# A mixture-of-experts stage cut into 71 chunks that are planned on the chip

**Profiler page.** How to read it: one execution, slowest core, us unless ns; L and a number is a source line. 1 busy time by engine, 2 the same in 40 slices (tenths; PEclk the granted TensorE clock), 3 DMA queues, 4 the chain that set the end, 5 groups by cost and what they waited for, 6 DMA issues and landing times. The chain is left out here.

```text
span 4477.1 us, 86026 instructions
## 1 busy us (share of the span) xinstructions
PE 3956.7 (88%) x28288; PEld 2990.8 (67%) x28288; DVE 2833.6 (63%) x7786; ACT 1154.8 (26%) x1906; POOL 1935.2 (43%) x1739
## 2 busy tenths in 40 slices
PE   3759898888988888898884999999999999999998
PEld 2535555545555554555442998889898898889897
DVE  9946667667766766776663555555565555655554
ACT  4712222222222222222221221122212221212221
POOL 1223434444344444444432354545454454545444
PEclk9968878888887888888886999999999999999999
DMA  3522222232222223222321223221211213232211
GB/s 71 135 80 63 66 63 57 62 68 63 60 66 62 65 60 69 62 60 66 70 52 46 49 32 63 41 51 26 42 23 24 48 28 61 43 61 43 36 28 22
DMA packets 258226, 244.55 MB, mean 55 GB/s; under 512 B 87033, under 2 KB 226409, under 8 KB 257952
## 3 DMA queue, kind: packets, MB, share of 16 engines
q1 hardware_dynamic: 176256, 159.83, 14.9%
q0 software_dynamic: 72512, 66.55, 9.8%
q10 hardware_dynamic: 9184, 14.68, 1.0%
HBM read 144.82 MB, written 120.89 MB: 59 GB/s over the span
## 5 line engine op out<-in xcount | busy, mean ns | idle before, releaser
L1458 PE MATMUL ps_y<-wb,hT 128*128 128x256 f32 x7872 | 975.8, 286 | 0.9 <-DVE hT L45 0.9
L1458 PEld LDWEIGHTS ps_y<-wb,hT 128*128 128x128 f32 x7872 | 959.6, 194 | 1.4 <-DVE hT L45 1.3
L1443 PE MATMUL ps_h<-xT_f,wa 128*128 128x512 f32 (+1 forms) x4224 | 934.7, 380 | 2.7 <-DVE xT_f L45 2.7
L1443 PEld LDWEIGHTS ps_h<-xT_f,wa 128*128 128x128 f32 x4224 | 763.5, 189 | 148.6 <-issue 3.0
L1339 ACT ACTIVATE h_raw<-ps_h 128x512 f32<-128x512 f32 (+1 forms) x704 | 406.2, 579 | 1540.7 <-PE ps_h L1443 1519.1
L1294 POOL DMA_INDIRECT x<-token_rows,tok_in x348 | 374.9, 1077 | 913.7 <-DVE ys L1407 808.9
L861 DVE TENSOR_REDUCE nmax<-psm 128x2 f32<-128x512 f32 (+1 forms) x768 | 509.8, 686 | 402.6 <-PE psm L1047 399.7
L602 ACT ACTIVATE pt<-pse 128x1024 f32<-128x1024 f32 x384 | 388.8, 1024 | 1090.8 <-PE pse L998 1089.0
L1316 POOL DMA_INDIRECT out_rows<-ys,tok_out x328 | 533.5, 1627 | 102.7 <-issue 102.7
L654 POOL TENSOR_TENSOR rstd<-rstd,halfneg 128x2 f32<-128x2 f32 x128 | 91.5, 715 | 1083.3 <-DVE rstd L751 1082.9
L1407 DVE TENSOR_SCALAR ys<-ps_y,x 128x256 f32<-128x256 f32 x328 | 144.0, 479 | 596.0 <-PE ps_y L1458 596.0
(11 more groups left out here) (170 smaller groups left out, 4861.0 us busy)
## 6 DMA issues: line engine op xcount, KB each, us to landing
split_parts<-split SPq DMA_DIRECT2D x64, 384.0 KB
token_rows<-xa SPq DMA_DIRECT2D x64, 264.0 KB, 2.2
h<-mixed SPq DMA_DIRECT2D x128, 128.0 KB, 2.3
x<-h SPq DMA_DIRECT2D x64, 256.0 KB, 9.3
out_rows<-base SPq DMA_DIRECT2D x64, 256.0 KB, 9.8
q_st<-split_parts SPq DMA_DIRECT2D x128, 96.0 KB
k_st<-split_parts SPq DMA_DIRECT2D x128, 96.0 KB
c_in<-in_cT SPq DMA_DIRECT2D x64, 128.0 KB, 2.8
```

The costliest lines, as they stand in the source:

```text
L1443: hmm = mm(ps_h[:, fb % HB, 0:w], wa[:, p, a, kc, fb * P:(fb + 1) * P], xT[:, o, kc, 0:w], start=(kc == k == 0), stop=(kc == KC - 1 and k ...
L1458: ymm = mm(ps_y[:, t // 2, t % 2], hT[:, b, a, fb, t * P:(t + 1) * P], wb[:, p, o, fb], start=(fb == k == 0), stop=(fb == FB - 1 and k == 2))
```

**Old kernel.**

- median of the runs: 4516.65 us
- span of the profiled execution: 4477.1 us
- token mixer: 0 to 260 us
- attention and routing: 260 to 2434 us
- first h phase of the experts: 2462.5 us
- last matmul of the experts: 4458.2 us

**Computes.**

```
probs = softmax(xf @ router_w.T);  k_probs, k_idx = top_k(probs, 2), renormalised
rank  = position of the pair among the pairs of its expert, in order of tokens
keep  = rank < capacity            # 1.25 * 16384 * 2 / 8 + 1 = 5121
h     = silu(buf[e] @ w1[e])       # 256 -> 1024
out   = h @ w2[e]                  # 1024 -> 256
y     = sum over the 2 pairs of k_probs * out * keep, + x
```

**Modification.**

- Slots: each expert's list now has room for 11 chunks of 512 (5632 slots), and 512 spare slots follow. A chunk is always 512 slots, and always 71 chunks are run, which is enough for any counts. The chip counts how many chunks each expert needs (from `carry`, stored as `counts`), and makes a table `place`: for each chunk the row of its list, and the rows of its weights; if the expert is the same as in the chunk before, the weights' rows are out of range. Chunks past the last used one read the spare slots, which hold no token; the first of them is taken for a change of expert.
- Weights: they are laid out as 64 pieces of 256 KB; one piece is loaded, split and stored (512 KB) in each step of attention. In the expert stage an indirect transfer for w1 and one for w2, issued in every chunk but the last, fetch 2 MB each at a change of expert (128 rows of 16 KB) and nothing otherwise. There is one buffer for each.
- Order on GpSimd: list, tokens, w1, w2, then the adds; the adds wait for those of the chunk before.
- The gate of a chunk is picked from the 8 gate columns by a one-hot row of its expert.

The diff, cut to its core:

```
-CAPP = (CAP + P - 1) // P * P
-ROWS = E * CAPP
+CHUNK = CT * P                                  # CT = 4
+CAPP = (CAP + CHUNK - 1) // CHUNK * CHUNK
+ROWS = E * CAPP + SPARE                         # SPARE = CHUNK
+NCH = (N * TOPK + E * (CHUNK - 1)) // CHUNK
...
 attention_and_routing, SyncE
+            sp.dma_start(wraw[:, 0], wsrc[0]).then_inc(wraw_in[0], 16)
+            def keep_quarter(i, p):
+                t, q = i + (p - 1) // 4, (p - 1) % 4
+                ...
+                to = wtab[bass.ds(t, 1)].rearrange("o q (h c) -> q (o h) c", h=2)[:, :, q * WQ:(q + 1) * WQ]
+                sp.dma_start(to, wspl[:, (p - 1) % 2].bitcast(FP32)).then_inc(wq_out[(p - 1) % 2], 16)
+            def quarters(i, p):
+                s3, s2, s1, r = stages(i, p)
+                if r:
+                    sp.wait_ge(wq_low, num(i, p, -1))
+                    settle(sp, passed)
+                    keep_quarter(i, p)
+                if not isinstance(i, int) or 0 <= p < B - 1:
+                    sp.dma_start(wraw[:, (p + 1) % 2], wsrc[bass.ds(i * 4 + p + 1, 1)].rearrange("o q c -> q (o c)"))\
+                      .then_inc(wraw_in[(p + 1) % 2], 16)
             def step(i, p):
                 ...
+                quarters(i, p)
                 if not isinstance(i, int) or p + 4 < B:
...
             pipeline(sp, step)
+            sp.wait_ge(rank_read, B)
+            sp.dma_start(counts, carry[:]).then_inc(counts_out, 16)
+            sp.wait_ge(counts_out, 16)
...
 ScalarE, at the end of a step
+                if s3:
+                    act.wait_ge(wraw_in[p % 2], 16 * pairs(i, p, 0))
+                    if not first(i, p, -2):
+                        act.wait_ge(wq_out[p % 2], 16 * pairs(i, p, -2))
+                    nc.scalar.activation(wspl[:, p % 2, 0], wraw[:, p % 2], ACT.Copy).then_inc(wq_high, 1)
...
 GpSimd, after base and ahead of the four scatters
+                if s3:
+                    pool.wait_ge(wq_high, num(i, p))
+                    if not first(i, p, -2):
+                        pool.wait_ge(wq_out[p % 2], 16 * pairs(i, p, -2))
+                    low(g_, wspl[:, p % 2, 1], wraw[:, p % 2], wspl[:, p % 2, 0]).then_inc(wq_low, 1)
...
 expert_mlps
-        wa = sb("wa", [P, 2, 2, KC, F], FP32R)
-        wb = sb("wb", [P, 2, 2, FB, H], FP32R)
+        wa = sb("wa", [P, 2, KC, F], FP32R)
+        wb = sb("wb", [P, 2, FB, H], FP32R)
...
+        def experts(engine, chunk):
+            for u in range(UNROLL):              # UNROLL = 4
+                chunk(0, u)
+            with engine.Fori(1, NCH // UNROLL) as i:
+                for u in range(UNROLL):
+                    chunk(i, u)
+            for u in range(NCH % UNROLL):
+                chunk(NCH // UNROLL, u)
...
 GpSimd, start
+            g.memset(wa[:].bitcast(FP32), 0.0).then_inc(cleared, 1)
+            g.memset(wb[:].bitcast(FP32), 0.0).then_inc(cleared, 1)
+            ...
+            pool.wait_ge(plan_ready, 1)
+            def fetch_weights(w, index, done):
+                g.indirect_dma_start(w[:].rearrange("q a k f -> q (a k f)").bitcast(FP32), None, wrows,
+                                     bass.IndirectOffsetOnAxis(index, 0),
+                                     bounds_check=2 * E * P - 1, oob_is_err=False).then_inc(done, 16)
+            ...
+            fetch_list(0, place[:, 1, 0:1])
+            fetch_list(1, place[:, 2, 0:1])
+            fetch_weights(wa, place[:, 1, 1:2], wa_in)
+            fetch_weights(wb, place[:, 1, 2:3], wb_in)
+            pool.wait_ge(tok_ready, 1)
+            gather(0, 0)
+            fetch_list(0, place[:, 3, 0:1])
+            pool.wait_ge(tok_ready, 2)
+            gather(1, 1)
 GpSimd, a chunk
+                if exists(i, u, 1):
+                    pool.wait_ge(at_ready, c + 1)
+                if exists(i, u, 3):
+                    pool.wait_ge(tok_ready, c + 2)
+                    fetch_list(1 - b, at[:, u, 0:1])
+                if exists(i, u, 2):
+                    pool.wait_ge(tok_ready, c + 3)
+                    pool.wait_ge(gated, c + 1)
+                    gather(b, (u + 2) % UNROLL)
+                if exists(i, u, 1):
+                    pool.wait_ge(h_pe, 8 * c + 8)
+                    fetch_weights(wa, at[:, u, 1:2], wa_in)
+                    pool.wait_ge(y_pe, 2 * c + 2)
+                    fetch_weights(wb, at[:, u, 2:3], wb_in)
+                pool.wait_ge(y_scaled, 2 * c + 4)
+                if exists_before(i, u, 1):
+                    pool.wait_ge(added[1 - b], twos(i, u, 1) * 64)
+                for t in range(C):
+                    g.indirect_dma_start(
+                        out, bass.IndirectOffsetOnAxis(tok[:, u, t:t + 1], 0), ys[:, b, t, :], None,
+                        bounds_check=N - 1, oob_is_err=False, compute_op=ALU.add).then_inc(added[b], 16)
...
 VectorE, the plan (21 operations), then a chunk
+            dve.wait_ge(plan_in, 16 * 7)
+            link(v.tensor_tensor(more[:], along(cnt[:], PERE), over[:], ALU.is_gt))
+            link(v.tensor_reduce(nch[:], more[:], AX.X, ALU.add))
+            ...
+            link(v.tensor_tensor(past[:], along(number[:], E), across(end[:], NT), ALU.is_ge))
+            ...
+            def find(i, u):
+                n = number_of(i, u)
+                v.tensor_copy(at[:, u, 0:1], place[:, bass.ds(n + 4, 1), 0])
+                v.tensor_copy(at[:, u, 1:3], place[:, bass.ds(n + 2, 1), 1:3].rearrange("q o k -> q (o k)"))\
+                    .then_inc(at_ready, 1)
+            ...
+                if exists(i, u, 2):
+                    convert(b, (u + 2) % UNROLL, 16 * (twos(i, u, 2) + 1))
+                v.tensor_tensor(gsel[:], x[:, b, :, GATE:GATE + E],
+                                own[:, bass.ds(c + 1, 1), :].to_broadcast([P, C, E]), ALU.mult)\
+                    .then_inc(gsel_ready, 1)
+                dve.wait_ge(gsel_ready, c + 1)
+                v.tensor_reduce(gate[:], gsel[:], AX.X, ALU.add).then_inc(gated, 1)
...
 TensorE, a chunk
-                if u == 0:
-                    pe.wait_ge(w_ready, 4 * i + (2 * p + 2))
+                pe.wait_ge(wa_in, 16 * c + 16)
                 pe.wait_ge(xT_ready, c + 1)
...
+                pe.wait_ge(wb_in, 16 * c + 16)
+                for t in range(C):
```

More of the change, by code:

```diff
@@ L56, in token_mixer @@
     K0 = 32
+    assert ROWS % P == 0
     LV = [32, 64, 128]
@@ L1204, in expert_mlps @@
         ys = sb("ys", [P, 2, C, H])
[L1205 to L1208, removed]
+        held = sb("held", [P, 2, C])
+        tok = sb("tok", [P, UNROLL, C], U32)
+        cnt = sb("cnt", [P, E])
+        over = sb("over", [P, E, PERE])
+        upto = sb("upto", [P, E, E])
+        number = sb("number", [P, NT])
+        first_row = sb("first_row", [P, NT])
+        spare_row = sb("spare_row", [P, 1])
+        part = sb("part", [P, 1])
+        more = sb("more", [P, E, PERE])
+        nch = sb("nch", [P, E])
+        summed = sb("summed", [P, E, E])
+        end = sb("end", [P, E])
+        jump = sb("jump", [P, E])
+        past = sb("past", [P, NT, E])
+        moved = sb("moved", [P, NT, E])
+        owner = sb("owner", [P, NT])
+        srow = sb("srow", [P, NT])
+        fresh = sb("fresh", [P, NT])
+        wrow = sb("wrow", [P, NT])
+        own = sb("own", [P, NT, E])
+        place = sb("place", [P, NT, 3], U32)
+        at = sb("at", [P, UNROLL, 3], U32)
+        gsel = sb("gsel", [P, C, E])
+        gate = sb("gate", [P, C])
         ps_t = ctx.enter_context(nc.psum_tensor("ps_t", [P, KC, C * P], FP32))
@@ L1329, in _, with chunk @@
             act.sem_inc(silu_done, HB)
-            def chunk(i, p, j, u, tiles, last):
-                b = half_of(p, u)
-                c = number(i, p, j, u)
-                w = C * P if tiles == C else 2 * P
+            def chunk(i, u):
+                c = number_of(i, u)
                 for fb in range(FB):
@@ new lines, in _ @@
+            link(v.tensor_scalar(fresh[:, 1:], fresh[:, 1:], -SKIP, None, ALU.mult))
+            link(v.scalar_tensor_tensor(wrow[:, 1:], owner[:, 1:], float(P), fresh[:, 1:], ALU.mult, ALU.add))
+            link(v.tensor_scalar(wrow[:, 1:], wrow[:, 1:], part[:], None, ALU.add))
+            v.tensor_scalar(own[:, :, 0], past[:, :, 0], -1.0, 1.0, ALU.mult, ALU.add)
+            v.tensor_tensor(own[:, :, 1:], past[:, :, 0:E - 1], past[:, :, 1:], ALU.subtract)
+            v.tensor_copy(place[:, 1:, 0], srow[:, 1:])
@@ L1378, in _ @@
-            low(v, wa[:, 0, 1], wa_raw[:], wa[:, 0, 0]).then_inc(w_ready, 1)
-            low(v, wb[:, 0, 1], wb_raw[:], wb[:, 0, 0]).then_inc(w_ready, 1)
-            dve.wait_ge(held_in, 16 * E)
-            v.tensor_scalar(tok[:], held[:], -1.0, TAG, ALU.mult, ALU.add).then_inc(tok_ready, 1)
-            turned(1)
-            def chunk(i, p, j, u, tiles, last):
-                b = half_of(p, u)
-                c = number(i, p, j, u)
-                w = C * P if tiles == C else 2 * P
+            dve.wait_ge(plan_ready, 1)
@@ L1412, in _ @@
```

(7 more changed lines are left out.)

268 lines of the change are left out of this document (136 added, 132 removed).

**Effect.** Change in run time: -4.5%.

The changed kernel takes 4319.55 us (median of 4 runs, 4304.38 to 4325.67) against 4521.09 for the kernel before, measured beside it: 0.9553 of it, 95% interval 0.9503 to 0.9603. The forecast was 4315 us. Its profiled execution has a span of 4312.4 us at a mean clock of 0.872, and a run time of 4314.2: what lies around the span is 1.8 us.

What follows compares the result with a forecast made beforehand. TensorE was taken to bound the expert loop (98% busy); idle time, mainly waits for row maxima, and clock to cost in attention. Block -294 and attention +93 give -201 from 4516.65: 4315 us, range 4234 to 4375 (8 in 10: 4205 to 4420).

Steps and rivals of the forecast that it cites:

- Expert loop without waits: Expert loop: 71 full chunks 23.30 us apart, with first and last chunk corrected, take 1655.0 us.
- Weight fetch: Expert loop: w1 arrives 3 us late at eight changes, plus 1.5 us slower h phase each: 36 us, between 0 and 96.
- the case with no wait, 4279 us: Expert loop: by the skill's fit 2 MB land in 6.8 us, when needed; the 36 us vanish, total some 4279.
- Rival D: Expert loop: empty weight fetches are not free, each of 71 chunks waits 2 us: +142, 4457 us; chance 0.05.
- Start: Start of the expert block: first tokens stand behind 4 MB of weights; +10.5 us on 28.2, between 0 and +25.
- Tail: After the last matmul: a full chunk's adds and their landing still end it, 18.8 us as before.
- Block: Whole expert stage, start, loop, weight fetch and tail: 1748.5 us against 2042.8, so -294.
- Attention: Attention: 768 KB per step ahead of the maxima's write add 2.9 us to each of 32 long waits: +93 us.
- the two issues of 0.9 us: Attention, SyncE: issuing the added store and load costs 0.9 us per step, covered by a 2.6 us gap.
- Rival A: Attention: the added bytes pass on idle DMA engines beside the stacks' small packets, costing nothing: 4222 us; chance 0.26.
- Rival C: Attention: maxima late after long steps too, so short steps are lost: +350, in all +56, 4573 us; chance 0.08.
- Rival B: Expert stage: weights late, 96 us in place of 36, and 15 more at the start: 4390 us; chance 0.10.

Runs made afterwards that it cites:

- e8: The changed kernel with GpSimd fetching the next chunk's w1 ahead of the token gather instead of behind it: 4303.69 us, 0.9512 of the kernel before.
- e3: The kernel before with only attention's weights work added (load, split, store each step; table not read): 4554.85 us, 1.0184 of the kernel before.
- e9: The changed kernel with the edits of e4 and e8, and the first tokens fetched ahead of w2 at the expert stage's start: 4209.78 us, 0.9299 of before.
- the change again: The changed kernel unaltered, measured again on the same chip as e8, e9 and e10: 4332.88 us, 0.9563 of the kernel before.
- e4: The changed kernel with the weight pieces' store and load moved on SyncE's queue behind the read back of the row maxima: 4173.2 us, 0.936 of before.
- e1b: The changed kernel without the weight pieces' loads, splits and stores in attention; the table is an input of unsplit weights: 0.9358 of the kernel before.
- e5: The changed kernel with every split weight piece stored twice, the second time to a table nothing reads: 0.9672 of the kernel before.
- e10: Like e9, but maxima written and read back on ScalarE's queue, and weight pieces behind the store of the tokens' rows: 4240.43 us, 0.9388 of before.

**Why the prediction held, and where its terms were off.**

Expert loop without waits: forecast 1655.0, measured 1655.3 in e8. The 1.5 us behind a wait: 1.56.

Weight fetch: forecast 36 us, eight times 3 of wait and 1.5 of clock; measured 22.1 us of waits (2.8 on the mean, 3.6 at most), and a loop of 1685.6 for 1655.0: 31. The issue came at 16.8 for 16.4, and 2 MB landed in at most 9.5 us, for 8.9 and the 1 added. By the fit of the Trainium skill (DMA: Bandwidth & Descriptors, Anatomy of one DMA) the estimate is 6.8 us for 2 MB; here the trace differs, also in e8, where no gathers stand ahead of the fetch (8.7 us at most), and the case with no wait, 4279 us, did not come.

Empty fetches: of 70 fetches of wa the median landed in 2.1 us, and no wait of TensorE names one outside the eight. Rival D falls.

Start: forecast 38.7 us, measured 38.6, which is luck: errors of some 3 us cancel. VectorE's plan ended 15.0 us after the block's beginning and not 12.4, and from the issue of wa the first tokens took 2605.56 - 2590.09 = 15.5 us and not 18.8: 4 MB pass faster than by the earlier trace rows.

Tail: 18.8 forecast, 4312.4 - 4295.7 = 16.7 measured. The prediction had carried before's number over.

Block: 1740.9 measured, 1748.5 forecast, -302 for -294 us.

Attention: +93 forecast. e3 measures +92; the medians of the runs, 4319.55 - 4521.09 = -201.5, say -201.5 + 301.9 = +100; e9 on one chip with the change won back 87. The two profiles show +137, from 2434.3 to 2571.5, mostly because before's profiled execution lay 40 us under its median. The mechanism is the one named, the bytes ahead of the maxima at the end of each short step. Its size is read from pairs on one chip: from the moment the maxima are ready to TensorE's start a short step's end takes 13.7 us in the change again and 11.1 in e9, 11.3 in e3 and 9.3 in e4. That is +2.6 and +2.0 us for the 2.9 of the sum. (Between the profiles of the change and of before it is 3.0.) The waits of TensorE that end short steps were forecast at 8 us and are 7.7 on the mean.

The agreement of +93 with +92 is partly luck. The sum was 2.9 us of waiting, 32 times, and put nothing for TensorE's slower clock behind longer waits, which the term of the weight fetch did count. Waits and clock together make the measured number: between e3 and e4 they are 52 us of waiting and 42 of busy time, between the change again and e9 77 (252.6 against 175.7) and 8 (1884.4 against 1876.9). The wait was put too high and the clock at nothing.

A second step missed: the prediction had called the two issues of 0.9 us covered by an idle gap. Where a short step ends, the write is issued 0.95 and 0.64 us after the maxima are ready in the two profiles of the change, against 0.39 before and 0.09 in e4 and e9. In e1b, which has no quarters, it is 0.65, so a part of this goes with the chip; on one chip the quarters add 0.55 (the change again against e9) and 0.17 (e3 against e4).

Rival A (bytes hidden) is excluded by e3 and e4. The rule of the Trainium skill that was cited against it (DMA: Bandwidth & Descriptors, Why a DMA increments its semaphore by 16) is not tested by these runs: they show that the bytes did not pass beside, not on which engines they ran. Rival C did not come at 768 KB and shows its first signs in e5. Rival B's 96 us had no sign.

**What to carry to other kernels.**

Before bytes are added to a queue, look for a small transfer on the critical path that is issued behind them, and put the bytes behind its completion; the same 768 KB a step cost 92 us ahead of it and nothing that could be told after it. To move the small transfer to another engine's queue is not the same: here it gained 1.0% in the kernel before, and e10, which has both moves, is slower than e9. Once one such load has been found, move the old ones too: the kernel's own 256 KB were worth another 1.3%, give or take 0.6.

**What the hardware showed that was not expected.**

One VectorE operation on 8 columns took 2.42 us. VectorE and GpSimd at the block's start, in the change:

```profile
2576.79 3.51 POOL L1337 MEMSET wb<- 128x4096 f32 x1
...
2577.39 0.22 DVE L1442 TENSOR_TENSOR summed<-nch,upto 128x64 f32<-128x64 f32 x1
2577.65 0.22 DVE L1443 TENSOR_REDUCE end<-summed 128x8 f32<-128x64 f32 x1
2577.91 2.42 DVE L1444 TENSOR_SCALAR jump<-nch 128x8 f32<-128x8 f32 x1
...
2580.36 0.79 DVE L1445 TENSOR_TENSOR past<-number,end 128x584 f32<-128x584 f32 x1
```

It ends at 2580.33, the memset at 2580.30, while the two operations just ahead, inside the memset, took 0.22 each. The profiles of e4 and e9 have the same: 2.43 and 2.38 us, ending 0.03 and 0.02 behind the memset. The Trainium skill (SBUF — State Buffer, SBUF: two separate sides) has a port pair that GpSimd holds for a whole instruction, and that VectorE needs in its two-port modes, or with two inputs from SBUF only against an instruction of GpSimd that reads SBUF. A memset only writes, so this agrees with the TENSOR_TENSOR not being blocked; that the TENSOR_SCALAR ran in a two-port mode no row shows. No run here moved the memset. It is 2.2 of the 2.6 us by which the plan was late.

The time to issue is itself no constant: on SyncE 0.4 us where the queue had drained, 5.5 us where the stacks' reads and the quarter stood in it. The kernel before has such an issue too (out_rows<-base at 1555.13, 5.26 us).

How long a transfer took to land depended more on its place than on its size: the store of 512 KB took 3.5 us or 11.9, the load of 256 KB 2.7 or 11.2.
